# Splitting an early weight gather into three groups, a weight load into halves, and starting a cache gather behind later blocks, in a four-layer kernel

## The chip, the cores and the metric

The kernel runs on the eight cores of one Trainium2 chip. Each core takes four of the 32 sequences and works on them alone; the cores share nothing but the chip's memory. The metric is the device time in microseconds (us) of the slowest core.

## What is computed

Four residual layers, one after the other, on 32 sequences of 32 tokens of 512 numbers, all in float32:

```python
x = x + L0(x)   # (x @ B[ids].T) @ A[ids].T, rank 16, one of 8 adapters for each sequence
x = x + L1(x)   # x @ weight[ids].T: one of 16 full 512 x 512 weights for each sequence
x = x + L2(x)   # x @ W.T + 0.5 * (x @ lora_A[ids]) @ lora_B_w.T, rank 32
x = x + L3(x)   # attention:
# q, k, v = x @ Wq.T (32 heads of 128), x @ Wk.T, x @ Wv.T (8 heads of 128)
# q, k: root-mean-square norm times q_norm_w, k_norm_w, then rotary embedding
# keys and values: 512 cached ones of the sequence (masked by its length), then the 32 new ones
# softmax over the keys, times the values, times Wo (512 x 4096)
```

## The kernel before, in words

A core holds its 4 x 32 = 128 tokens as the 128 columns of `x_t`, in four chunks `kc` of 128 inputs. The trace leaves numbers out of names: `x_t` stands for `x_t` and `x3_t`, `w` for `w2`, `l_tok` for `l1_tok`, `in_l_w` for each layer's weights.

**Layers 0 to 2** run once. Layer 1 (the experts) needs a whole weight for each of the four sequences, 1 MB each: POOL gathers them by indirect DMA into `w_exp` (line 348). It does so in two groups: first chunks 0 to 2 of the four sequences (four gathers of 768 KB, semaphore `exp_in[0]`), then chunk 3 (four of 256 KB, `exp_in[1]`). PE waits for the first group ahead of chunk 0 and for the second ahead of chunk 3 (lines 881 to 888), then tells `l1_done`. ACT copies the result, PE turns it, DVE adds it. Layer 2 multiplies by `w2a`, then by `w2` in two halves of the outputs `h` (lines 904 to 914). `w2` is one DMA of 1 MB that SP issues after waiting for `exp_in[0]` (lines 294 and 295). The norm vectors (`norm_w`, 128 KB) were issued by SP before that wait; DVE reads them for its rotary tables (lines 676 to 683).

**Projections.** Twelve weight blocks `m` of 1 MB (two of K, two of V, eight of Q) come in over SP's queue: blocks 0 to 3 into `w_in`, 4 to 7 into `w_more`, 8 to 11 into `w_in` again (lines 305 to 320). SP waits for `l1_done` ahead of block 4, and for the projection that frees the place ahead of blocks 8 to 11. PE takes block after block (`project`, line 917); in between it turns normed blocks (`turn_qk`), and from block 10 on it also turns cached keys (`turn_k`) and computes scores.

**Attention.** 32 units `s` (sequence and K head). For each, PE turns keys, ACT and DVE split them into a high and a low part, PE computes scores, DVE adds the mask and finds the extreme (`reduce`), ACT takes exponentials, DVE normalises, PE turns the probabilities and multiplies by the values. The orders of every engine are written out by hand. ACT's for units 3 to 6 is the loop at line 565; `o_high` (line 523) takes the high part of a finished group of four units.

**Gathers of the caches.** K of sequence 0 comes in two gathers of 1 MB (`k_pairs`), which POOL issues when block 4 and block 6 have landed (lines 381 to 384); PE waits for both ahead of `turn_k(0)`. All later K and V gathers move 2 MB each and hang on attention's progress.

Indirect gathers of POOL and loads of SP are two queues that share the core's 16 DMA engines.

Of the kernel before, what the change touches and what calls it, by code (L numbers as in the profile page):

```python
# [19 lines left out]
P = 128  # L20
B_ALL, S, DM = 32, 32, 512
B = B_ALL // NCORES
T = B * S
KC = DM // P
# [10 lines left out]
KB, VB, QB, OB = 2, 2, 8, 8  # L35
# [7 lines left out]
R2, N2 = 32, 5  # L43
# [34 lines left out]
def build(nc, a, out):  # L78
    with ExitStack() as ctx:
        def sb(name, shape, dt=F32):  # L80
            return ctx.enter_context(nc.sbuf_tensor(name, [P] + shape, dt))

        def sem(name):
            return ctx.enter_context(nc.semaphore(name))

        x_t, x3_t = sb("x_t", [KC, T]), sb("x3_t", [KC, T])
# [32 lines left out]
        def place(name, shape, dt=F32):  # L119
            t = nc.alloc_sbuf_tensor_at(name, [P] + shape, dt, offset=at[0])  # L120
            size = mybir.dt.size(dt)
            for n in shape:
                size *= n
            at[0] += -(-size // 32) * 32
            return t
# [7 lines left out]
        attn_end = at[0]  # L133
        at[0] = early
        w0b, w0a = place("w0b", [KC, P]), place("w0a", [DM])
        w2, w2a, w2b = place("w2", [KC, DM]), place("w2a", [KC, N2 * R2]), place("w2b", [DM])
        l1_tok = place("l1_tok", [DM])
        at[0] = max(at[0], attn_end)

# [27 lines left out]
        ps = ctx.enter_context(nc.psum_tensor("ps", [P, 8, 512], F32))  # L167

        L0_LOW, L0_OUT, L1_OUT, L1_TURN, L2_LOW, L2_OUT = 0, 1, 2, (3, 4), 5, (6, 7)
# [11 lines left out]

        ids_in, const_in, x_in, norm_in, numbered = (
            sem("ids_in"), sem("const_in"), sem("x_in"), sem("norm_in"), sem("numbered"))
        w0b_in, w0a_in, w2a_in, w2_in, w2b_in = (
            sem("w0b_in"), sem("w0a_in"), sem("w2a_in"), sem("w2_in"), sem("w2b_in"))
        w2b_copied = sem("w2b_copied")
        exp_in = [sem(f"exp_in{h}") for h in range(2)]
        k_in = [sem(f"k_in{b}") for b in range(B)]
        v_in = [sem(f"v_in{b}") for b in range(B)]
        vn_in = [sem(f"vn_in{b}") for b in range(B)]  # L190
# [29 lines left out]
        def tile(t):  # L220
            return slice(P * t, P * (t + 1))
# [4 lines left out]
        def seq(b):  # L226
            return slice(S * b, S * (b + 1))
# [10 lines left out]
        def block_home(m):  # L238

            return w_more[:, m - WRING] if WRING <= m < 2 * WRING else w_in[:, m % WRING]  # L240

        def block_ready(m):

            if WRING <= m < 2 * WRING:
                return more_ready[m - WRING], 16
            return w_ready[m % WRING], 16 * max(m // WRING, 1)
# [13 lines left out]
        def w_low_ready(eng, c):  # L260
            if on_pool[c]:
                eng.wait_ge(w_lo_pool, sum(on_pool[:c + 1]))
            else:
                eng.wait_ge(w_lo_dve, c + 1 - sum(on_pool[:c + 1]))
# [18 lines left out]
        @block.sync  # L283
        def _(sp):
            sp.dma_start(ids[:], a["ids"]).then_inc(ids_in, 16)
            sp.dma_start(x_t[:], a["x_t"]).then_inc(x_in, 16)
            sp.dma_start(w0b[:], a["l0_b"]).then_inc(w0b_in, 16)
            sp.dma_start(w0a[:], a["l0_a"]).then_inc(w0a_in, 16)

            sp.dma_start(w2b[0:R2], a["l2_b"]).then_inc(w2b_in, 16)  # L290
            sp.dma_start(w2a[:], a["l2_a"]).then_inc(w2a_in, 16)
            sp.dma_start(norm_w[:], a["norms"]).then_inc(norm_in, 16)

            sp.wait_ge(exp_in[0], 16 * B)
            sp.dma_start(w2[:], a["l2_w"]).then_inc(w2_in, 16)

            def load_new_values(b):
                if b >= 2:

                    sp.wait_ge(group_done, HK // GROUP * (b - 1))  # L300
                for u in range(GROUP):
                    sp.dma_start(v_new[seq(u), b % 2, :, u],
                                 v_tok[seq(b)].rearrange("p (g u d) -> p g u d", u=GROUP, d=HD)[:, :, u]).then_inc(vn_in[b], 16)

            for m in range(NPRO + OB):
                if m == WRING:

                    sp.wait_ge(l1_done, 1)
                elif NPRO <= m < NPRO + WRING:

                    sp.wait_ge(pv_done, (HK // 2, HK - 1, SPLIT_FROM - 3, SPLIT_FROM - 1)[m - NPRO])
                old = m - (WRING if m >= NPRO else 2 * WRING)
                if 0 <= old < NPRO:

                    sp.wait_ge(proj_done, old + 1)
                elif old >= NPRO:

                    for c in range(KC * (old - NPRO + 1) - 2, KC * (old - NPRO + 1)):
                        w_low_ready(sp, c)
                sp.dma_start(block_home(m), a["l3_w"][m]).then_inc(block_ready(m)[0], 16)  # L320
                if m == NPRO - 1:
                    sp.wait_ge(v_padded, 1)
                    sp.wait_ge(v_copied, VB)
                    sp.wait_ge(proj_done, NPRO - 1)
                    load_new_values(0)
                    load_new_values(1)
                if m == NPRO + 1:
                    load_new_values(2)
                    load_new_values(3)

            for h in range(2):
                cols = slice(DM // 2 * h, DM // 2 * (h + 1))
                sp.wait_ge(y_copied, h + 1)
                sp.dma_start(out[:, cols], out_sb[:, cols]).then_inc(out_stored, 16)
            sp.wait_ge(out_stored, 32)
# [3 lines left out]
        def _(pool):  # L339
# [3 lines left out]
            nc.gpsimd.iota(positions[:], pattern=[[1, VCH], [VCH, P]], base=0, channel_multiplier=0).then_inc(numbered, 1)  # L343
            pool.wait_ge(idx_ready, 1)

            for h, (kcs, table) in enumerate(((slice(0, KC - 1), "l1_w"), (slice(KC - 1, KC), "l1_w_last"))):
                for b in range(B):
                    gather(w_exp[:, b, kcs].rearrange("p k n -> p (k n)"), a[table], e_idx[:, b:b + 1], exp_in[h])
            nc.gpsimd.memset(v_new[:].rearrange("p b g u d -> p (b g u d)"), 0.0).then_inc(v_padded, 1)
# [28 lines left out]
            pool.wait_ge(l1_done, 1)  # L378

            pool.wait_ge(idx_ready, 3)  # L380
            for h, m in enumerate((KB + VB, KB + VB + 2)):

                pool.wait_ge(*block_ready(m))
                gather(k_buf[0][:, 2 * h:2 * h + 2].rearrange("p c n -> p (c n)"), a["k_pairs"], k0_idx[:, h:h + 1], k_in[0])
# [48 lines left out]
        def _(act):  # L433
# [66 lines left out]
            def exponentials(s):  # L500
                act.wait_ge(max_done, s + 1)
                if s >= 2:

                    act.wait_ge(p_turned, s - 1)
                nc.scalar.activation(pr[:, s % 2, 0:KEYS], sm[:, s % 2], ACT.Exp,  # L505
                                     bias=sm_min[:, s % 2:s % 2 + 1], scale=-1.0,
                                     accum_out=row_sum[:, s % 2:s % 2 + 1]).then_inc(exp_done, 1)
# [8 lines left out]
            def copy_new(g):  # L516

                act.wait_ge(new_turned, g + 1)
                if g >= 2:
                    act.wait_ge(group_done, g - 1)  # L520
                nc.scalar.copy(pt_new[:, g % 2], ps[:, PT_B, 0:P]).then_inc(new_copied, 1)
# [43 lines left out]
            for s in range(3, DEEP):  # L565
                split_k_high(s + 1)
                if s == 3:
                    store_qk(8)
                elif s == 6:
                    store_qk(9)  # L570
                copy_pt(s - 2)
                if s - 2 == GROUP - 1:
                    copy_new(0)
                if s - 3 == GROUP - 1:
                    o_high(0)
                exponentials(s)
            split_k_high(DEEP + 1)
            for s in range(DEEP, UNITS + 3):
                if s + 2 < UNITS:
# [276 lines left out]
        def _(pe):  # L856
            def mm(o, lhsT, rhs, start, stop):
                return nc.tensor.matmul(o, lhsT, rhs, start=start, stop=stop)  # L858
# [20 lines left out]

            pe.wait_ge(l0_added, 1)  # L880
            for kc in range(KC):
                if kc == 0:
                    pe.wait_ge(exp_in[0], 16 * B)
                elif kc == KC - 1:
                    pe.wait_ge(exp_in[1], 16 * B)
                for b in range(B):
                    ins = mm(ps[seq(b), L1_OUT], x_t[:, kc, seq(b)], w_exp[:, b, kc], kc == 0, kc == KC - 1)
            ins.then_inc(l1_done, 1)
# [12 lines left out]
            for kc in range(KC):  # L901
                ins = mm(ps[R2 * kc:R2 * (kc + 1), L2_LOW, T:2 * T], w2a[:, kc, P:N2 * R2], x_t[:, kc], True, True)
            ins.then_inc(l2_low_done, 1)
            pe.wait_ge(w2_in, 16)
            for h in range(2):
                for n in range(2):
                    for kc in range(KC):

                        mm(ps[:, L2_OUT[h], tile(n)], w2[:, kc, tile(2 * h + n)], x_t[:, kc], n == 0 and kc == 0, False)
                pe.wait_ge(w2b_copied, 1)  # L910
                pe.wait_ge(l2_masked, 1)
                for n in range(2):
                    ins = mm(ps[:, L2_OUT[h], tile(n)], w2b[:, tile(2 * h + n)], low[:], False, n == 1)
                ins.then_inc(l2_done, 1)
# [240 lines left out]
```

## Time and profile before

| | us |
|---|---|
| median of 3 runs | 201.48 (200.87 to 201.54) |
| the profiled execution | 201.86 |
| its span on the slowest core (5) | 200.1 |
| spans of the eight cores | 197.4 to 200.1 |
| PE, DVE, ACT, POOL busy, core 5 | 179.1, 129.9, 110.5, 58.9 |
| moved by DMA, core 5 | 45.41 MB, 227 GB/s over the span |

The profile shows one execution on its slowest core, core 5. Its span runs from the first to the last instruction; 1.8 us of the execution lie outside. The layers 0 to 2 take the first 34 us, the projections run to about 82 us, attention to about 173 us, and the output projection (begun at 169 us) closes. PE is busy 90% of the span, but the share is not the same everywhere: in the first 20 us it mostly waits, and from 104 us on it does not pause. Starts and lengths of PE's rows are in us; a float32 matmul appears as two records, a matmul of two high and low parts as one.

### The profile page before, as it was taken

Reading aid. Unit: us, or ns where it says so; the run is one execution under the profiler, and the core shown is the slowest. Engines: PE = TensorE matmul, PEld = TensorE weight load, DVE = VectorE, ACT = ScalarE, POOL = GpSimd, SP = SyncE. Lnnn points to the kernel's source line nnn. Section 1 sums busy time; section 2 is a strip of 40 time slices with the busy share of each in tenths; the row PEclk is TensorE's granted clock in tenths of the full one; section 3 lists DMA queues with packets and bytes.
Section 4 is the critical chain, followed back from the end, with each engine's and each line's share of the span. In section 5 each row is a group of like instructions: output and inputs, shape, how many; then the busy total and the mean of one; then the engine's idle time right before and its main releaser. Section 6 shows DMA issues by size and latency. Waiting matters only on the chain.

```text
span 200.1 us, 3409 instructions; the slowest of 8 cores (197.4 to 200.1 us)
## 1 busy us (share of the span) xinstructions
PE 179.1 (90%) x1132; PEld 147.1 (74%) x1132; DVE 129.9 (65%) x349; ACT 110.5 (55%) x291; POOL 58.9 (29%) x118
## 2 busy tenths in 40 slices
PE   2530989999998999899999999999999999999993
PEld 2430248444443456589989999999999999999993
DVE  2053024191399789999888887979788786057770
ACT  2006010352456577788677677767877666258751
POOL 3780000001113244470311453441456540002220
PEclk9999999999999999999999999999999999999999
DMA  6999899999999928999798899608425924006601
GB/s 72 288 321 327 229 313 310 324 308 347 318 324 328 360 106 246 264 356 240 270 313 282 285 324 211 242 0 276 175 72 170 367 54 183 0 3 208 211 0 52
DMA packets 7856, 45.41 MB, mean 227 GB/s; under 512 B 1152, under 2 KB 2688, under 8 KB 4000
## 3 DMA queue, kind: packets, MB, share of 16 engines
q1 hardware_dynamic: 5504, 24.13, 37.6%
q0 software_dynamic: 2192, 20.97, 32.9%
q8 instruction: 9, 0.15, 0.3%
q10 hardware_dynamic: 144, 0.10, 0.2%
q14 instruction: 7, 0.06, 0.1%
HBM read 44.41 MB, written 0.26 MB: 223 GB/s over the span
## 4 chain that ended last, share of the span: by engine, by line
PE 52%; DVE 2%; ACT 1%; issue 1%; POOL 1%; ACTq 0%
PE ps L858 39%; PE ps L999 6%; PE ps L972 5%; DVE sm L749 1%; PE ps L1006 0%; DVE k_lo L790 0%; POOL r_cos L279 0%; ACT pr L505 0%; POOL r_cos L280 0%; DVE r_out L727 0%; DVE r_sin L697 0%; DVE r_cos L697 0%; ACT k_hi L498 0%; PE ps L953 0%; ACT r_out L595 0%
## 5 line engine op out<-in xcount | busy, mean ns | idle before, releaser
L858 PE MATMUL ps<-pt,v_buf 128*128 128x128 f32 x256 | 33.8, 275 | 0.0
L858 PEld LDWEIGHTS ps<-pt,v_buf 128*128 128x128 f32 x256 | 31.2, 192 | 0.0
L858 PE MATMUL ps<-w_in,x_t 128*128 128x512 f32 x64 | 29.1, 594 | 0.9 <-DMA w_in<-in_l_w 0.9
L505 ACT ACTIVATE pr<-sm,sm_min 128x544 f32<-128x544 f32 x32 | 24.0, 749 | 5.3 <-DVE sm_min L749 5.2
L498 ACT CAST k_hi<-ps 128x512 fp32r<-128x512 f32 x32 | 18.6, 584 | 13.3 <-PE ps L972 13.3
L273 POOL TENSOR_TENSOR w_lo<-w_in,w_hi 128x512 fp32r<-128x512 f32 x11 | 14.5, 1322 | 38.5 <-ACT w_hi L537 27.8
L749 DVE CUSTOM_DVE_ANT_0 sm<-ps,mask 128x544 f32<-128x544 f32 x32 | 23.1, 721 | 2.8 <-issue 1.9
L790 DVE TENSOR_TENSOR k_lo<-ps,k_hi 128x512 fp32r<-128x512 f32 x32 | 22.0, 689 | 3.9 <-ACT k_hi L498 3.9
L465 ACT ACTIVATE sq_out<-ps 128x128 f32<-128x128 f32 x40 | 11.1, 277 | 22.8 <-PE ps L858 21.8
L858 PE MATMUL ps<-k_hi,qo_hi 128*128 128x288 f32 x64 | 21.7, 338 | 1.6 <-DVE sm_min L749 1.5
L858 PEld LDWEIGHTS ps<-w_in,x_t 128*128 128x128 f32 x64 | 11.5, 190 | 12.7 <-issue 11.0
L514 ACT COPY pt<-ps 128x512 f32<-128x512 f32 x32 | 18.2, 570 | 3.4 <-PE ps L999 3.4
L999 PE MATMUL ps<-consts_sb,pr 128*128 128x128 f32 x128 | 19.4, 274 | 0.0
L972 PE MATMUL ps<-consts_sb,k_buf 128*128 128x128 f32 x128 | 19.0, 272 | 0.0
L858 PE MATMUL ps<-k_hi,qo_lo 128*128 128x288 f32 x64 | 18.4, 287 | 0.0
L858 PE MATMUL ps<-k_lo,qo_hi 128*128 128x288 f32 x64 | 18.3, 287 | 0.0
L766 DVE TENSOR_SCALAR pr<-pr,row_inv 128x512 f32<-128x512 f32 x32 | 15.9, 496 | 0.0
L972 PEld LDWEIGHTS ps<-consts_sb,k_buf 128*128 128x128 f32 x128 | 14.7, 140 | 1.1 <-DVE k_lo L790 0.6
L273 DVE TENSOR_TENSOR w_lo<-w_in,w_hi 128x512 fp32r<-128x512 f32 x21 | 13.4, 693 | 2.9 <-ACT w_hi L537 2.9
L999 PEld LDWEIGHTS ps<-consts_sb,pr 128*128 128x128 f32 x128 | 14.7, 141 | 0.6 <-DVE pr L766 0.2
L537 ACT CAST w_hi<-w_in 128x512 fp32r<-128x512 f32 x24 | 13.1, 617 | 3.5 <-PE ps L858 3.5
L858 PE MATMUL ps<-w_more,x_t 128*128 128x512 f32 x32 | 14.4, 592 | 0.0
(106 smaller groups left out, 335.0 us busy)
## 6 DMA issues: line engine op xcount, KB each, us to landing
w_in<-in_l_w SPq DMA_DIRECT2D x16, 1024.0 KB, 11.4
w_more<-in_l_w SPq DMA_DIRECT2D x4, 1024.0 KB, 22.5
w<-in_l_w SPq DMA_DIRECT2D x1, 1024.0 KB, 8.2
v_new<-v_tok SPq DMA_DIRECT2D x16, 32.0 KB, 10.0
w2a<-in_l_a SPq DMA_DIRECT2D x1, 320.0 KB, 6.6
x_t<-in_x_t SPq DMA_DIRECT2D x1, 256.0 KB, 4.5
w0b<-in_l_b SPq DMA_DIRECT2D x1, 256.0 KB, 5.5
w0a<-in_l_a SPq DMA_DIRECT2D x1, 256.0 KB, 6.0
```

What stands on the lines that cost most here:

```text
L273: ops.tensor_tensor(w_lo[:, q % 2, chunk(part)], w_in[:, (NPRO + q) % WRING, chunk(part)], w_hi[:, q % 2, chunk(part)].bitcast(F32), ALU.s ...
L465: nc.scalar.activation(sq_out[:], ps[:, PROJ[m], tile(h)], ACT.Square, accum_out=stat[:, n % 2, SQ, h:h + 1]).then_inc(sq_done, 1)
L498: nc.scalar.copy(k_hi[:, s % 2, 0:L], ps[:, KT_BANK[s]]).then_inc(k_hi_done, 1)
L505: nc.scalar.activation(pr[:, s % 2, 0:KEYS], sm[:, s % 2], ACT.Exp, bias=sm_min[:, s % 2:s % 2 + 1], scale=-1.0, accum_out=row_sum[:, s % ...
L514: nc.scalar.copy(pt[:, s % 2], ps[:, PT_A]).then_inc(pt_copied, 1)
L537: nc.scalar.copy(w_hi[:, q % 2, chunk(part)], w_in[:, m % WRING, chunk(part)]).then_inc(w_hi_done, 1)
L749: nc.vector.tensor_tensor_reduce(out=sm[:, p], in0=ps[:, 0:2].rearrange("p b n -> p (b n)")[:, SC:SC + KEYS], in1=mask[:, b % 2], scale=-S ...
L766: nc.vector.tensor_scalar(pr[:, p, 0:L], pr[:, p, 0:L], row_inv[:, p:p + 1], None, ALU.mult).then_inc(p_normed, 1)
L790: nc.vector.tensor_tensor(k_lo[:, s % 2, 0:L], ps[:, KT_BANK[s]], k_hi[:, s % 2, 0:L].bitcast(F32), ALU.subtract).then_inc(k_lo_done, 1)
L858: return nc.tensor.matmul(o, lhsT, rhs, start=start, stop=stop)
L972: ins = nc.tensor.transpose(ps[:, KT_BANK[s], tile(c)], k_buf[b][:, c, tile(k)], ident)
L999: ins = nc.tensor.transpose(ps[:, PT_A, tile(c)], pr[:, s % 2, tile(c)], ident)
```

## The change

Five things change, and no arithmetic with them.

1. The experts' gathers come in three groups: chunks 0 and 1 of the four sequences (four of 512 KB, `exp_in[0]`), chunk 2 (four of 256 KB, `exp_in[1]`), chunk 3 (four of 256 KB, `exp_in[2]`). PE waits ahead of chunks 0, 2 and 3.
2. `w2` is laid out and loaded in two halves of the outputs, 512 KB each, with a semaphore for each; PE waits for each ahead of its own half.
3. SP waits for `exp_in[1]`, now the second of three groups, ahead of `w2`, and issues `norm_w` behind both halves.
4. K of sequence 0 is gathered when blocks 6 and 7 have landed, not 4 and 6.
5. On ACT, in the loop over units 3 to 6, the exponentials of a unit stand ahead of `o_high`.

```diff
-        w2, w2a, w2b = place("w2", [KC, DM]), place("w2a", [KC, N2 * R2]), place("w2b", [DM])
+        w2, w2a, w2b = place("w2", [2, KC, DM // 2]), place("w2a", [KC, N2 * R2]), place("w2b", [DM])
...
             sp.dma_start(w2b[0:R2], a["l2_b"]).then_inc(w2b_in, 16)
             sp.dma_start(w2a[:], a["l2_a"]).then_inc(w2a_in, 16)
+            sp.wait_ge(exp_in[1], 16 * B)
+            for h in range(2):
+                sp.dma_start(w2[:, h], a["l2_w"][h]).then_inc(w2_in[h], 16)
             sp.dma_start(norm_w[:], a["norms"]).then_inc(norm_in, 16)
-
-            sp.wait_ge(exp_in[0], 16 * B)
-            sp.dma_start(w2[:], a["l2_w"]).then_inc(w2_in, 16)
...
-            for h, (kcs, table) in enumerate(((slice(0, KC - 1), "l1_w"), (slice(KC - 1, KC), "l1_w_last"))):
+            for h, (kcs, table) in enumerate(((slice(0, 2), "l1_w"), (slice(2, 3), "l1_w_third"), (slice(3, 4), "l1_w_last"))):
                 for b in range(B):
                     gather(w_exp[:, b, kcs].rearrange("p k n -> p (k n)"), a[table], e_idx[:, b:b + 1], exp_in[h])
...
-            for h, m in enumerate((KB + VB, KB + VB + 2)):
+            for h, m in enumerate((6, 7)):
...
                     copy_new(0)
+                exponentials(s)
                 if s - 3 == GROUP - 1:
                     o_high(0)
-                exponentials(s)
...
             for kc in range(KC):
-                if kc == 0:
-                    pe.wait_ge(exp_in[0], 16 * B)
-                elif kc == KC - 1:
-                    pe.wait_ge(exp_in[1], 16 * B)
+                if kc != 1:
+                    pe.wait_ge(exp_in[max(kc - 1, 0)], 16 * B)
...
-            pe.wait_ge(w2_in, 16)
             for h in range(2):
+                pe.wait_ge(w2_in[h], 16)
```

POOL's queue from the experts' gathers to the first new keys, before (-) and after (+), with the semaphores that each row waits for (`more_ready0`, `2`, `3` say that blocks 4, 6, 7 have landed; `128x512` is 128 rows of 512 numbers):

```order
-L341 DMA w_exp<-in_l_w,e_idx 128x1536 [waits idx_ready]
-L341 DMA w_exp<-in_l_w,e_idx 128x1536 x3
+L341 DMA w_exp<-in_l_w,e_idx 128x1024 [waits idx_ready]
+L341 DMA w_exp<-in_l_w,e_idx 128x1024 x3
+L341 DMA w_exp<-in_l_w_third,e_idx 128x512 x4
 L341 DMA w_exp<-in_l_w_last,e_idx 128x512 x4
 L349 MEMSET v_new 128x2048
-L341 DMA k_buf_61<-in_k_pairs,k_idx 128x2048 [waits idx_ready,more_ready0,l1_done]
-L341 DMA k_buf_61<-in_k_pairs,k_idx 128x2048 [waits more_ready2]
+L341 DMA k_buf_61<-in_k_pairs,k_idx 128x2048 [waits idx_ready,more_ready2,l1_done]
+L341 DMA k_buf_61<-in_k_pairs,k_idx 128x2048 [waits more_ready3]
 L374 COPY k_hi<-kn_hi 128x32 [waits kn_lo_done]
```

Four gathers have been added, so that the last one stands behind eleven others and no longer behind seven; both gathers of K wait for a later block.

SP's queue from the small early loads to the first blocks (`w_57` is `w2`):

```order
 L290 DMA w2b<-in_l_b 32x512
 L291 DMA w2a<-in_l_a 128x640
-L292 DMA norm_w<-in_norms 128x256
-L295 DMA w_57<-in_l_w 128x2048 [waits exp_in0]
+L294 DMA w_57<-in_l_w 128x1024 [waits exp_in1]
+L294 DMA w_57<-in_l_w 128x1024
+L295 DMA norm_w<-in_norms 128x256
 L320 DMA w_in<-in_l_w 128x2048 x4
```

The norm vectors have moved behind the wait and behind both halves; the blocks now stand behind three loads that follow the wait, where one stood before.

ACT's queue at unit 6, where the first group of four units ends (L505 is the exponentials, L526 is `o_high`, L498 the high part of the next keys):

```order
 L489 CAST qo_hi<-ps 128x512
 L514 COPY pt<-ps 128x512
+L505 ACTIVATE pr,row_sum<-sm,sm_min 128x544
 L526 CAST qo_hi<-ps 128x4x128
-L505 ACTIVATE pr,row_sum<-sm,sm_min 128x544
 L498 CAST k_hi<-ps 128x512 x2
```

The exponentials have moved ahead of `o_high`, which leaves `o_high` next to the split of the keys.

## Rows read from the trace of the kernel before

**Rows 1.** Spans and granted clock of three cores.

```profile
core 0: 197.4 us, clock 0.997
core 1: 200.0 us, clock 1.000
...
core 5: 200.1 us, clock 0.998
```

**Rows 2.** Timeline, PE, core 5: start, length, line, operation, count, [idle before <-releaser].

```profile
20.45 5.88 PE L858 MATMUL ps<-w_exp,x_t 128*32 128x512 f32 x32 [8.53 <-DMA w_exp<-in_l_w,e_idx]
...
27.93 1.48 PE L858 MATMUL ps<-x_t,w2a 128*128 128x128 f32 x16 [0.40 <-DVE x_t L646]
29.34 2.05 PE L858 MATMUL ps<-x_t,w 128*128 128x128 f32 x16
...
33.91 13.90 PE L858 MATMUL ps<-w_in,x_t 128*128 128x512 f32 x32
```

**Rows 3.** Timeline, PE, the experts' matmuls on core 0, then core 1.

```profile
19.27 5.11 PE L858 MATMUL ps<-w_exp,x_t 128*32 128x512 f32 x32 [7.77 <-DMA w_exp<-in_l_w,e_idx]
...
20.84 6.14 PE L858 MATMUL ps<-w_exp,x_t 128*32 128x512 f32 x32 [9.82 <-DMA w_exp<-in_l_w,e_idx]
```

**Rows 4.** Timeline, PE's weight loads in the experts, core 5.

```profile
23.84 0.22 PEld L858 LDWEIGHTS ps<-w_exp,x_t 128*32 128x32 f32 x4 [0.63 <-issue]
24.69 0.22 PEld L858 LDWEIGHTS ps<-w_exp,x_t 128*32 128x32 f32 x4 [0.63 <-issue]
25.29 0.13 PEld L858 LDWEIGHTS ps<-w_exp,x_t 128*32 128x32 f32 x4 [0.37 <-issue]
```

**Rows 5.** Timeline, POOL, core 5: the fourth of eight gathers, and the eighth.

```profile
7.76 0.94 POOL L341 DMA_INDIRECT w_exp<-in_l_w,e_idx  x1 [0.27 <-issue]
...
12.66 0.97 POOL L341 DMA_INDIRECT w_exp<-in_l_w_last,e_idx  x1 [0.27 <-issue]
```

**Rows 6.** Tile view of w_exp: from issue to landing, fourth gather, then the eighth.

```profile
DMA to landing us min/median/max: 12.5/12.5/12.5
...
DMA to landing us min/median/max: 10.3/10.3/10.3
```

**Rows 7.** Stretch 18 to 20: busy PE, PEld, DVE, ACT, POOL; clock; DMA share, GB/s.

```profile
18.00:20.00 2.00, 0.00 (x0) 0.00 (x0) 0.00 (x0) 1.96 (x4) 0.00 (x0) 1.00 0.93 313
```

**Rows 8.** Tile view: w2 (issued at 20.33), then block 0 (issued at 20.70).

```profile
DMA to landing us min/median/max: 8.2/8.2/8.2
...
DMA to landing us min/median/max: 10.8/10.8/10.8
```

**Rows 9.** Timeline, POOL: K's two gathers; then a V gather's time to landing.

```profile
45.67 0.96 POOL L341 DMA_INDIRECT k_buf<-in_k_pairs,k_idx  x1 [30.22 <-DMA w_more<-in_l_w]
...
51.13 0.95 POOL L341 DMA_INDIRECT k_buf<-in_k_pairs,k_idx  x1 [4.50 <-DMA w_more<-in_l_w]
...
DMA to landing us min/median/max: 11.6/11.6/11.6
```

**Rows 10.** Tile view: K's second gather; then block 9, issued at 40.98.

```profile
DMA to landing us min/median/max: 13.9/13.9/13.9
...
DMA to landing us min/median/max: 26.6/26.6/26.6
```

**Rows 11.** Timeline, PE, core 5: blocks 8 and 9, and the first keys turned.

```profile
64.88 1.98 PE L858 MATMUL ps<-w_in,x_t 128*128 128x512 f32 x4 [0.88 <-DMA w_in<-in_l_w]
...
67.14 3.60 PE L858 MATMUL ps<-w_in,x_t 128*128 128x512 f32 x8
...
72.73 0.60 PE L972 MATMUL ps<-consts_sb,k_buf 128*128 128x128 f32 x4
```

**Rows 12.** Timeline, core 5: ACT at unit 6, then PE's next wait.

```profile
99.13 0.59 ACT L526 CAST qo_hi<-ps 128x512 fp32r<-128x512 f32 x1 [1.17 <-PE ps L858]
99.61 0.76 ACT L505 ACTIVATE pr<-sm,sm_min 128x544 f32<-128x544 f32 x1
...
102.44 0.37 PE L858 MATMUL ps<-k_hi,qo_hi 128*128 128x288 f32 x1 [0.41 <-DVE sm_min L749]
```

More of the change, by code:

```diff
@@ L183, in build @@
             sem("ids_in"), sem("const_in"), sem("x_in"), sem("norm_in"), sem("numbered"))
-        w0b_in, w0a_in, w2a_in, w2_in, w2b_in = (
-            sem("w0b_in"), sem("w0a_in"), sem("w2a_in"), sem("w2_in"), sem("w2b_in"))
+        w0b_in, w0a_in, w2a_in, w2b_in = sem("w0b_in"), sem("w0a_in"), sem("w2a_in"), sem("w2b_in")
+        w2_in = [sem(f"w2_in{h}") for h in range(2)]
         w2b_copied = sem("w2b_copied")
-        exp_in = [sem(f"exp_in{h}") for h in range(2)]
+        exp_in = [sem(f"exp_in{h}") for h in range(3)]
         k_in = [sem(f"k_in{b}") for b in range(B)]
@@ L903, in _ @@
             ins.then_inc(l2_low_done, 1)
-            pe.wait_ge(w2_in, 16)
             for h in range(2):
+                pe.wait_ge(w2_in[h], 16)
                 for n in range(2):
                     for kc in range(KC):
-                        mm(ps[:, L2_OUT[h], tile(n)], w2[:, kc, tile(2 * h + n)], x_t[:, kc], n == 0 and kc == 0, False)
+                        mm(ps[:, L2_OUT[h], tile(n)], w2[:, h, kc, tile(n)], x_t[:, kc], n == 0 and kc == 0, False)
                 pe.wait_ge(w2b_copied, 1)
@@ L1121 @@
         "l0_a": np.asarray(L0_cond_A).transpose(0, 2, 1).reshape(N0 * R0, DM),
-        "l1_w": l1_w[:, :, :KC - 1].reshape(-1, (KC - 1) * DM), "l1_w_last": l1_w[:, :, KC - 1].reshape(-1, DM),
-        "l2_w": fold(L2_cond_W),
+        "l1_w": l1_w[:, :, :2].reshape(-1, 2 * DM), "l1_w_third": l1_w[:, :, 2].reshape(-1, DM), "l1_w_last": l1_w[:, :, KC - 1].reshape(-1, DM),
+        "l2_w": fold(L2_cond_W).reshape(P, KC, 2, DM // 2).transpose(2, 0, 1, 3),
         "l2_a": fold(lora_a.transpose(0, 2, 1).reshape(N2 * R2, DM)),
```

## The prediction

> **What bounds the kernel now.** I read the spans of the cores first, then PE's timeline from the start, then the times to landing of the loads that PE waits for. The chain that the page prints reaches back only into attention, so the first 80 us have to be read from these.
>
> On core 5 the experts' matmuls start at 20.45, after 8.53 us of idle time that ends with a gather, and take 5.88 us, to 26.33 [rows 2]. They end at 24.38 on core 0 and at 26.98 on core 1 [rows 3]. Taken from the spans of 200.1, 197.4 and 200.0 us [rows 1], that leaves 173.8, 173.0 and 173.0 us: after the experts each core needs the same time, so the end of the experts' stage decides a core's span. Core 5 has 0.7 us more, and one wait explains it: its block 8 lands late and costs PE 0.88 us [rows 11], of which 0.2 must come back later. So three things bound the kernel: the landing of the experts' weights, the landing of the projection blocks, and behind both a run of PE work that only moves as a whole.
>
> The experts' stage is slow for two reasons. Its matmuls wait for 3 MB at once: the fourth gather lands at 7.76 + 12.5 = 20.3 [rows 5, 6]. And they run at two paces: the last groups of four weight loads stand 0.85 us apart, then 0.60 [rows 4]; from the last load at 25.29 to the end at 26.33 there are two groups of matmuls, 1.04 us. Eight such groups, two for each chunk with the four sequences side by side, fill the 5.88 us. The slow pace, twice the fast one, is what an engine shows that has been idle for 8.53 us; the two fit the clock's levels of 1.2 and 2.4 GHz, though the printed clock reads 1.00 there.
>
> **Part 1, the experts in three groups.** The bytes are the same, less the 128 KB of the norm vectors that now come later: 0.13 MB at 313 GB/s is 0.4 us [rows 7]. The engines' share is 0.93 there, so landing is a matter of the queue, and bytes in order land when they did. The first 2 MB, two thirds of what had landed at 20.3, should be there at about 17. Chunks 0 and 1 then take four slow groups, 3.4 us, to about 20.5; chunk 2 has landed by 19.9 (20.3 less 0.4) and takes 1.7 us at most, to 22.2. So PE waits for chunk 3 alone. Today its last gather lands at 12.66 + 10.3 = 23.0 [rows 5, 6], unnoticed, since PE gets to it at 24.7. The lower bound of the new landing is 22.6. The upper one comes from POOL: four gathers in rows 5 take 4.9 us, so the last is issued at 12.66 + 4.9 = 17.5. A V gather of 2 MB into idle engines lands 11.6 us after issue [rows 9], 6.7 of them for its bytes at 313 GB/s, so one of 256 KB needs about 4.9 + 0.8 = 5.7 us: 23.2, and 23.5 with `w2` beside it. I take 22.9, nearer to the queue's bound because the engines are busy. Chunk 3 then takes 0.1 us to wake and 1.05 at the fast pace: the experts end at 24.05 instead of 26.33, **a gain of 2.3 us on core 5**. The bounds are 2.6 (landing at 22.6) and 0.8 (landing at 23.5, slow pace, 1.9 us). For core 1 I take 24.35, 0.3 later, as its stage starts 0.4 later than core 5's today: 2.6 us. Core 0, early today, can hardly gain.
>
> Here a page speaks against the change. The Trainium skill, "DMA: Bandwidth & Descriptors", "Rules for kernel authors", asks for 1 MB and more per DMA, and its "Anatomy of one DMA" puts about 2 us of fixed cost on each; four more gathers would by that cost up to 8 us if nothing overlapped, and the sum would come out some 5 us slower. The trace disagrees as long as the queue is full: the engines' share was 0.93 with eight gathers in flight.
>
> **Part 2, layer 2.** All of it follows the experts: PE asks for `w2` at 29.34 [rows 2], so now at about 27.0, and for its second half at 29.4. Today the whole lands at 20.33 + 8.2 = 28.5 [rows 8]. The first half needs half the bytes and is issued at about 19.9; between 24 and 26.5 is my estimate, with 28.1 as the end from above. So the halves keep a wait of up to 1 us away, and I count nothing. SP issues two loads more ahead of block 0; its queue is full, so this costs nothing. The norm vectors land behind the second half, about 28.5 to 29; their tables are DVE work beside PE's second half of layer 2, with some 1 us of cover; without it the price is 0 to 0.5 us. Block 0 lands at 20.70 + 10.8 = 31.5 [rows 8], with the same bytes ahead of it as before; PE asked for it at 33.91 [rows 2] and will ask at 31.6. That is tight but met.
>
> **Part 3, K behind blocks 6 and 7.** K's gathers were issued at 45.67 and 51.13, when blocks 4 and 6 had landed [rows 9], and shared the engines with blocks 7 and 8. Now the first goes out at about 50.7 and the second about 3.4 us later (1.05 MB at 313 GB/s), at 54.1. By the time block 8 lands, the engines have to move blocks 7, 8 and one gather, not two: 3.15 MB from 50.7 on is 10.1 us, so 60.8 at the latest. PE asked for block 8 at 64.0 and will at 61.7: the wait of 0.88 is gone, worth **0.65 us on core 5** and nothing on core 1. What is late next is block 9. Today it lands at 40.98 + 26.6 = 67.6 [rows 10]. With everything moved ahead of it 5.25 MB take 16.8 us, to 67.5; if the second gather is half served by then, 65.0 to 66. PE starts it at 68.86 today, four records into the last row of rows 11, and then at 68.86 - 0.88 - 2.3 = 65.7. The new wait is between 0 and 1.8 us; two queues that share evenly put it near the lower end, and I take **0.3 us lost**. The keys: issued at 54.1 and 13.9 us under way [rows 10], they are in by 68.0; PE turns them at 72.73 [rows 11], then at about 69.5. POOL has nothing queued behind the two gathers before the first new keys, so its wait holds nobody up.
>
> **Part 4, the exponentials ahead of `o_high`.** At unit 6 ACT waits 1.17 us for the group's matmuls before `o_high`, and the exponentials behind it start at 99.61; later PE waits 0.41 us on DVE [rows 12]. In the new order the exponentials run in ACT's idle time, and the split of the next keys moves up by their length, 0.76. PE's wait of 0.41 is what can be won: **0.4 us**, between 0 and 0.76. After that PE doesn't pause, so every gain reaches the end.
>
> **The sum.** Core 5: 2.3 + 0.65 + 0.4 - 0.3 = 3.05, to 197.05. Core 1: 2.6 + 0.4 - 0.3 = 2.7, to 197.3. Core 0: about 0.4, to 197.0. The slowest span goes from 200.1 to 197.3, 2.8 us. The profiled execution took 201.86 for its 200.1, so it would read 199.1; off the median of 201.48 it is **198.7 us**.
>
> **The rivals.**
>
> *The clock falls between the groups.* PE now works in bursts: 5 us, a wait of about 1, one chunk, then layer 2. If the wait brings the slow pace back, chunk 3 takes 1.9 instead of 1.05, and layer 2, some 6 us of PE work from 26.8 to 33.9, runs slowly until the pace rises; today the rise took 4.2 us or more (20.45 to the load at 24.69, rows 2 and 4), so up to 2.1 us more. The gain shrinks by 0.85 to 3.0: 199.6 to 201.7. Against it: after its wait of 0.88 us PE's four records of block 8 took 1.98 us, nearly the steady pace (8 in 3.60) [rows 11]. For it: nothing in the trace shows a wait of 1 to 2 us after so short a burst. The Trainium skill, "TensorE: Matmul & The Clock Gate", "HAM oscillation", tells of a kernel whose short bursts between DMA waits began cold each time; by that this rival is what to expect.
>
> *Landing is a latency, not a queue* (slower than before). The eighth gather took 10.3 us, and the four small ones all took about as long. If the last gather takes 10.3 from its new issue at 17.5, it lands at 27.8, the experts end at 28.95, 2.6 later, and with 0.65 and 0.4 gained core 5 loses about 1.6; core 1 would lose about 2: 203.5. It decides from a landing of about 26. Against it stands the share of 0.93: a queue that is served without a pause.
>
> *The transfers take the gain back.* If block 9 or the keys come at the upper ends above, 1.8 us are lost, not 0.3: 200.2. The change then hardly moves the end, although the experts do what they should.
>
> **How the numbers follow.** Forecast 0.70, clock 0.13, transfers 0.10, latency 0.07. The forecast's own terms (0.8 to 2.6 for the experts, 0 to 0.76 for ACT, 0 to 0.65 for block 8) reach from 197.9 to 200.2. The range takes the transfers and the better half of the clock's case in: 197.7 to 200.5. A measurement of this kernel tells about 0.5% apart, here 1 us: faster means below 200.47. To faster go nearly all of the forecast, the transfers, and half of the clock's case, 0.85; to within 0.5% 0.08; to slower the latency, 0.07.
>
> **What would show it.** Right: the experts' first matmuls at 17 to 18, their end near 24, the last two groups of weight loads about 0.43 apart; no wait ahead of block 8; PE's wait of 0.41 at unit 8's scores gone; the same 173 us, less about 0.4, from the experts' end to the span's end. Wrong: a landing of the last gather past 24, groups 0.85 apart after it, a wait ahead of `w2` or block 0, or a wait of over 0.5 us ahead of block 9 or the first turned keys.

## The result and the profile after

| | before | after |
|---|---|---|
| median, us | 201.3 (7 runs) | 203.17 (7 runs) |
| after : before | | 1.0093, 95% interval 1.0073 to 1.0112 |
| the profiled execution, us | 201.86 | 203.17 |
| its slowest span, us | 200.1 (core 5) | 201.4 (core 7) |

The forecast was 198.7 (197.7 to 200.5), faster. The kernel became **slower**, by 0.9%. Two of the four batches of runs below (e1 to e4, e13 to e15) ran on chips on which the cores of every kernel were granted 0.92 to 0.98 of the clock (before's time there: 209.2 and 209.0), so of those kernels only rows up to block 0 are read.

The spans of the cores after, to hold against [rows 1]:

```profile
core 0: 196.1 us, clock 1.000
core 1: 200.4 us, clock 0.973
core 2: 196.3 us, clock 0.999
core 3: 196.2 us, clock 1.000
core 4: 196.4 us, clock 0.999
core 5: 195.4 us, clock 1.000
core 6: 198.7 us, clock 0.983
core 7: 201.4 us, clock 0.975
```

Five cores are at 195.4 to 196.4, better than the 197.3 that I forecast for the slowest. Three are not, and each of the three has lost clock. The metric is the slowest core, so these three decide. PE's timeline (start, length, line, operation, count, [idle before <-releaser]) on a core of the first kind, core 5, answers to [rows 2]:

```profile
15.77 4.42 PE L858 MATMUL ps<-w_exp,x_t 128*32 128x512 f32 x24 [4.40 <-DMA w_exp<-in_l_w,e_idx]
21.83 1.06 PE L858 MATMUL ps<-w_exp,x_t 128*32 128x512 f32 x8 [1.64 <-DMA w_exp<-in_l_w_last,e_idx]
...
24.50 1.49 PE L858 MATMUL ps<-x_t,w2a 128*128 128x128 f32 x16 [0.40 <-DVE x_t L646]
25.91 2.05 PE L858 MATMUL ps<-x_t,w 128*128 128x128 f32 x16
...
30.48 13.92 PE L858 MATMUL ps<-w_in,x_t 128*128 128x512 f32 x32
```

The experts end at 21.83 + 1.06 = 22.9, and 172.5 us later the span ends (173.0 before, on cores without a wait ahead of block 8). The same view of core 7:

```profile
16.05 4.21 PE L858 MATMUL ps<-w_exp,x_t 128*32 128x512 f32 x24 [4.49 <-DMA w_exp<-in_l_w,e_idx]
25.01 1.93 PE L858 MATMUL ps<-w_exp,x_t 128*32 128x512 f32 x8 [4.75 <-DMA w_exp<-in_l_w_last,e_idx]
...
28.79 2.63 PE L858 MATMUL ps<-x_t,w2a 128*128 128x128 f32 x16 [0.25 <-DVE x_t L646]
31.36 2.65 PE L858 MATMUL ps<-x_t,w 128*128 128x128 f32 x16
...
36.53 8.75 PE L858 MATMUL ps<-w_in,x_t 128*128 128x512 f32 x20
```

PE waits 4.75 us for chunk 3, not 1.64, and then the same eight matmuls take 1.93 us, not 1.06, `w2a` 2.63, not 1.49, the first half of `w2` 2.65, not 2.05. The windows of core 7 (busy PE, PEld, DVE, ACT, POOL; then the granted clock; DMA share, GB/s), then one of core 5, say why:

```profile
16.00:20.00 4.00, 3.95 (x24) 0.86 (x24) 0.00 (x0) 1.54 (x3) 3.46 (x4) 1.00 1.00 346
20.00:22.00 2.00, 0.26 (x4) 0.00 (x0) 0.00 (x0) 0.00 (x0) 0.37 (x1) 1.00 0.45 111
22.00:25.00 3.00, 0.00 (x0) 0.00 (x0) 0.00 (x0) 0.00 (x0) 0.00 (x0) 0.57 0.94 264
25.00:27.00 2.00, 1.93 (x8) 0.20 (x8) 0.00 (x0) 0.00 (x0) 0.00 (x0) 0.50 0.93 251
27.00:32.00 5.00, 4.32 (x23) 3.34 (x24) 1.27 (x4) 0.65 (x2) 0.00 (x0) 0.50 0.98 313
32.00:36.00 4.00, 4.00 (x35) 4.00 (x35) 1.79 (x10) 0.00 (x0) 0.00 (x0) 0.92 1.02 338
```

```profile
25.00:27.00 2.00, 2.00 (x23) 1.68 (x22) 0.90 (x4) 0.00 (x0) 0.00 (x0) 1.00 0.94 317
```

On core 7 the clock falls to its lower level, 1.2 GHz, while PE waits, and stays there through chunk 3 and half of layer 2; on core 5 it never falls. Three numbers make up each slow core's loss, all from PE's timeline:

| core | wait for chunk 3 | chunk 3 starts | takes | end of experts to block 0 | span |
|---|---|---|---|---|---|
| 5 | 1.64 | 21.83 | 1.06 | 7.59 | 195.4 |
| 6 | 3.21 | 23.18 | 1.94 | 8.75 | 198.7 |
| 1 | 3.26 | 23.32 | 1.94 | 10.27 | 200.4 |
| 7 | 4.75 | 25.01 | 1.93 | 9.59 | 201.4 |

Core 7 against core 5: 3.18 for the start, 0.87 for the pace of chunk 3, 2.00 for layer 2, together 6.05; the spans differ by 6.0. With the pace kept, by this sum, core 7 would have ended at 25.01 + 1.06 + 172.5 = 198.6, and core 1 at 196.9. So the late landing alone would still have been a gain; the clock turned it into a loss.

Two more rows of core 5 answer to [rows 11] and [rows 12]: blocks 8 and 9 on PE, then `o_high` on ACT at unit 6.

```profile
60.44 1.88 PE L858 MATMUL ps<-w_in,x_t 128*128 128x512 f32 x4
...
63.08 3.60 PE L858 MATMUL ps<-w_in,x_t 128*128 128x512 f32 x8
```

```profile
93.80 0.76 ACT L505 ACTIVATE pr<-sm,sm_min 128x544 f32<-128x544 f32 x1
...
95.09 0.59 ACT L526 CAST qo_hi<-ps 128x512 fp32r<-128x512 f32 x1 [0.44 <-PE ps L858]
```

No wait stands ahead of blocks 8 and 9, and the exponentials run in what was ACT's idle time: it waits 0.44 for the group, not 1.17.

### The profile page after: what moved, and what is told of

It reads as the page before. It is cut to its first block, busy times and chain, and to the rows that moved or that the text cites. A ratio compares the mean times of both kernels' runs of the same rounds, so it can differ in the third digit from the quotient of the medians.

```text
span 201.4 us, 3414 instructions; the slowest of 8 cores (195.4 to 201.4 us)
## 1 busy us (share of the span) xinstructions
PE 181.2 (90%) x1132; PEld 148.4 (74%) x1132; DVE 128.1 (64%) x349; ACT 110.7 (55%) x291; POOL 62.7 (31%) x122
## 4 chain that ended last, share of the span: by engine, by line
PE 53%; DVE 2%; POOL 1%; issue 0%; ACT 0%; ACTq 0%
PE ps L858 40%; PE ps L997 7%; PE ps L970 6%; PE ps L1004 0%; POOL r_cos L279 0%; POOL r_cos L280 0%; DVE k_lo L790 0%; DVE r_out L727 0%; DVE sm L749 0%; DVE r_sin L697 0%; DVE r_cos L697 0%; PE ps L951 0%; ACT r_out L595 0%; ACTq L79 0%; DVE pr_new L765 0%
## 5 line engine op out<-in xcount | busy, mean ns | idle before, releaser
L505 ACT ACTIVATE pr<-sm,sm_min 128x544 f32<-128x544 f32 x32 | 24.0, 751 | 4.7 <-DVE sm_min L749 4.7
L498 ACT CAST k_hi<-ps 128x512 fp32r<-128x512 f32 x32 | 18.7, 584 | 13.8 <-PE ps L970 13.8
L374 POOL CAST k_hi<-kn_hi 128x32 fp32r<-128x32 f32 x32 | 7.1, 222 | 23.6 <-PE ps L858 14.6
## 6 DMA issues: line engine op xcount, KB each, us to landing
w_more<-in_l_w SPq DMA_DIRECT2D x4, 1024.0 KB, 21.5
```

The source lines that it names most:

```text
L498: nc.scalar.copy(k_hi[:, s % 2, 0:L], ps[:, KT_BANK[s]]).then_inc(k_hi_done, 1)
```

## The experiments

The theory after the result: **the clock falls in the wait** between chunks 2 and 3, where that is long, and takes back more than the earlier start gives. Rivals: the late transfers alone cost the time; the K gathers or ACT's order cost it. A second question is why the last gather lands late on some cores. `keep_warm(n)` is a function of the kernel that runs `n` throw-away matmuls (two records each) into a bank that nothing reads. The medians of the two batches that are read only up to block 0 were 209.39 (e1), 210.36 (e2), 208.45 (e3) and 208.59 (e4) beside 209.21 for the kernel before, and 210.77 (e13), 208.64 (e14) and 208.0 (e15) beside 209.01; the times expected for these runs can't be held against them.

### Throw-away work in the wait: e1 and e14 (twelve), e5 and e15 (six)

```diff
+                if kc == KC - 1:
+                    keep_warm(6)     # 12 in e1 and e14
                 if kc != 1:
                     pe.wait_ge(exp_in[max(kc - 1, 0)], 16 * B)
```

e1:

> The changed kernel with twelve throw-away matmuls (128 x 128 identity) on PE between chunk 2 and chunk 3, so that PE is busy for about 2.7 us of the wait. Clock theory (the wait ahead of chunk 3 lets TensorE fall to the slow pace on some cores; those cores set the time): chunk 3 takes about 1.1 us on nearly every core, layer 2 runs at the fast pace, no core's span is over 199.5 unless its last gather lands past 25, and the median is 199 to 201. Landing theory (the late last gather alone makes it slow): the landing stays where it is and so does the median, 203. Cost theory (the throw-away matmuls stand in the way on cores where the gather was early): the early cores get up to 2 us later, 196 to 198.

e5:

> The changed kernel with six throw-away matmuls between chunk 2 and chunk 3 (about 1.5 us), half of the first trial's twelve, which held the pace on seven of eight cores but lasted 1 to 2 us longer than the wait. Clock theory: chunk 3 takes 1.06 us on every core whose last gather lands within about 1.5 us of the throw-away work's end, 1.9 on the others; the typical core's experts end near 23.5, and the time falls below the changed kernel's by 1 to 3 us, at or under that of the kernel before. Landing theory: the same time as the changed kernel.

e14:

> The changed kernel with twelve throw-away matmuls (about 2.9 us at the fast pace) between chunks 2 and 3. Theory that the wait costs the pace: chunk 3 takes 1.06 on all cores or all but one, layer 2 follows the experts by 3.0 us, every core's span is the experts' end plus 172.5; but the work outlasts the wait on the early cores by 1 to 2 us, so the slowest core is set by experts' ends of 24 to 26: 199.5 to 201. Rival, that the late transfers alone cost the time: 203, as without the throw-away work.

e15:

> The changed kernel with six throw-away matmuls (about 1.5 us) between chunks 2 and 3, as run before at 199.35. Theory that the wait costs the pace: waits left after the work stay below 2 us on most cores, 199 to 200.5; a run in which one core's last gather lands past 24.5 leaves a wait of over 2 us, the slow pace on that core, and 202 to 203. Rival, that the earlier 199.35 was that run's luck: 203, as the changed kernel.

**Measured.** e5: **199.35** (8 runs, 198.79 to 203.09), 0.9925 of before (0.9881 to 0.9969). On all eight cores chunk 3 took 1.06 to 1.07, block 0 followed the experts' end by 7.6 us (7.58 to 7.61), and the spans were 195.6 to 197.6. The slowest was core 4, whose last gather landed as late as 24.1; its timeline, then its windows:

```profile
16.37 5.30 PE L858 MATMUL ps<-w_exp,x_t 128*32 128x512 f32 x24 [5.25 <-DMA w_exp<-in_l_w,e_idx]
21.61 1.60 PE L858 MATMUL ps<-consts_sb 128*128 128x128 f32 x12
24.09 1.07 PE L858 MATMUL ps<-w_exp,x_t 128*32 128x512 f32 x8 [0.88 <-DMA w_exp<-in_l_w_last,e_idx]
```

```profile
22.00:25.00 3.00, 2.12 (x19) 1.18 (x18) 0.00 (x0) 0.00 (x0) 0.00 (x0) 1.00 1.00 298
25.00:27.00 2.00, 1.11 (x10) 0.67 (x7) 0.75 (x2) 0.65 (x2) 0.00 (x0) 1.00 1.02 300
```

The gather is later than on cores 1 and 6 of the changed kernel, the work in between does nothing but fill, and the clock stays at 1.00. In e14 chunk 3 took 1.06 to 1.07 on all cores, with no wait left; in e15 too, where one core still waited 1.71 us for a gather that landed at 24.86, and where block 0 kept cores 1 and 4 waiting for 2.21 and 1.17 us. e1 has the exception that fits the theory: on core 2 the gather came so late that 2.64 us of wait were left behind the work, and the pace was lost.

```profile
20.47 2.94 PE L858 MATMUL ps<-consts_sb 128*128 128x128 f32 x24
26.06 1.79 PE L858 MATMUL ps<-w_exp,x_t 128*32 128x512 f32 x8 [2.64 <-DMA w_exp<-in_l_w_last,e_idx]
```

**What follows.** Filling the wait alone, with every transfer where the change put it, takes 4.1 us off the 203.47 of the changed kernel in the same batch (e8) and turns the loss into a gain. The rival of late transfers alone falls. Twelve were too many: on the cores whose gather was early the work outlasted the wait, by up to 2.8 us (e14, core 6: landing 22.11, chunk 3 at 24.88). Six don't always fill it: in e5's highest run, 203.09, core 6 was granted 0.981 of the clock and ended at 201.3, the other seven at 196.0 to 197.4. The interval above leaves that run out.

### The change again: e8

> The changed kernel itself, for a second profile and times beside the others. Clock theory: again some of the eight cores, and other ones than in the first profile, show a wait of over 2 us ahead of chunk 3, take 1.9 us for it and end 3 to 5 us behind the cores that do not; the ratio to the kernel before is about 1.009. If one core is bound to be slow by its place, it is cores 1, 6 and 7 again.

**Measured.** 203.47 (12 runs), 1.0097 of before (1.0067 to 1.0127). Two other cores were slow this time, in the spans of the cores:

```profile
core 4: 196.5 us, clock 1.000
core 5: 200.7 us, clock 0.983
core 6: 201.4 us, clock 0.973
```

Core 5 had waited 3.17 us (chunk 3 took 1.83), core 6 3.92 us (1.93); the other six 0.08 to 1.85 us, and took 1.06 to 1.07. **What follows.** Which cores are hit changes from execution to execution; that some are does not, as the medians of the two show.

### Two groups again: e3 and e7

Only the experts' grouping is undone, and with it SP's wait ahead of `w2`, which is for the first of two groups again; `w2` in halves, the norm vectors, K and ACT stay as changed.

```diff
-            sp.wait_ge(exp_in[1], 16 * B)
+            sp.wait_ge(exp_in[0], 16 * B)
...
-            for h, (kcs, table) in enumerate(((slice(0, 2), "l1_w"), (slice(2, 3), "l1_w_third"), (slice(3, 4), "l1_w_last"))):
+            for h, (kcs, table) in enumerate(((slice(0, KC - 1), "l1_w"), (slice(KC - 1, KC), "l1_w_last"))):
...
```

e3:

> The changed kernel with the experts gathered in two groups again (chunks 0 to 2, then 3) and w2 behind the first group; w2 in halves, the norm vectors behind, K behind blocks 6 and 7 and the order on ACT stay. Clock theory: no wait ahead of chunk 3, no slow core, and only the small terms are left: 0.65 on cores that waited ahead of block 8, 0.4 on ACT, so the median is 200.2 to 200.8. If instead another part of the change makes it slow, the median stays near 203.

e7:

> The same kernel as the first two-group trial (only the gathers and the wait ahead of w2 are put back), timed again beside the others on one chip. Clock theory: 0.4 to 1 us below the kernel before (ratio 0.995 to 0.998), and clearly below the changed kernel. Other theory (something else in the change is slow): as slow as the changed kernel.

**Measured.** e7: **200.03** (199.78 to 200.5), 0.9939 of before (0.9916 to 0.9961). No wait inside the experts, which end at 24.2 to 25.6; block 0 follows 7.6 us later on every core; spans 196.8 to 198.0, on each core the experts' end plus 172.5. The row of the slowest, core 1:

```profile
19.59 6.04 PE L858 MATMUL ps<-w_exp,x_t 128*32 128x512 f32 x32 [7.96 <-DMA w_exp<-in_l_w,e_idx]
```

**What follows.** The loss sits in the grouping (with the wait ahead of `w2` that goes with it), and the rest of the change gains 0.6%. The experts start some 3 us later than in the changed kernel, but run through, end at 25.6 at the latest, where its latest core ended them at 26.9, and leave the pace to layer 2.

### K alone and ACT's order alone: e11 and e12

```diff
-            for h, m in enumerate((KB + VB, KB + VB + 2)):
+            for h, m in enumerate((6, 7)):      # e11, on the kernel before
```

e12 moves the one line of `exponentials(s)` on the kernel before.

e11:

> The kernel before with one edit: K of sequence 0 is gathered behind blocks 6 and 7. My term: the wait ahead of block 8 (0.4 to 0.9 us on some cores) goes, no new one ahead of block 9 as PE is not earlier, so 0 to 0.65 us, median 200.6 to 201.3. Rival: block 9 or the keys come late, 0.3 to 1.8 us slower.

e12:

> The kernel before with one edit: the exponentials ahead of o_high in ACT's loop over units 3 to 6. My term: PE's wait of 0.41 us ahead of the scores of unit 8 goes, 0.4 us on every core, median 200.8. Rival: the wait is filled by another and nothing changes.

**Measured.** e11: 202.12, 0.9993 (0.997 to 1.0016). e12: 201.4, 0.9971 (0.9948 to 0.9995). The start of block 8 on core 4, in e12 and then in e11:

```profile
64.28 1.98 PE L858 MATMUL ps<-w_in,x_t 128*128 128x512 f32 x4 [0.62 <-DMA w_in<-in_l_w]
```

```profile
63.80 1.88 PE L858 MATMUL ps<-w_in,x_t 128*128 128x512 f32 x4
```

**What follows.** Gathering K later does take the wait away, on all cores of e11; but in e12, without it, only cores 1, 4 and 6 had one (0.19, 0.62, 0.38), not the slowest. So it moves the time by nothing that this measures. ACT's order shows between the experts' end and the span's end: 172.4 to 172.6 us on seven cores of e12 (172.8 on core 4), 173.05 to 173.1 in e11, whose ACT keeps the old order. That is 0.5 us, and the ratio agrees.

### Later or smaller transfers beside the last gather: e2 and e13, e10

```diff
-            sp.wait_ge(exp_in[1], 16 * B)
+            sp.wait_ge(exp_in[2], 16 * B)       # e2 and e13: w2 behind the third group
```

e10 has two groups of two chunks each, `w2` behind the second, the rest as changed.

e2:

> The changed kernel with SP waiting for the third group of gathers, not the second, ahead of w2. Contention theory (w2, issued at 19 while the last gather is under way, makes that gather late on some cores): the last gather lands by 22.3 on every core, the wait ahead of chunk 3 stays under 2 us, no core falls to the slow pace, and the median is 198.5 to 200; w2's first half lands about 2.5 us later, which may cost up to 1 us ahead of layer 2. Issue theory (the twelfth gather is late because POOL issues it late): landings and the median stay, 203.

e13:

> The changed kernel, but SP waits for the third group of gathers, not the second, before it issues w2. If w2's load beside the last gather makes it land late, the last gather lands by 23.4 on every core and no core waits over 2 us between chunks 2 and 3; chunk 3 takes 1.06 on nearly all cores. w2 and block 0 are then late by 0 to 4 us, as the earlier run of the same kernel showed (7.8 to 11.8 us from the experts' end to block 0, not 7.58), so the time is 200.5 to 203. If the late landing has another source, one to three cores wait 3 us or more again, chunk 3 takes 1.8 to 1.9 there, and the time is above 203.

e10:

> The changed kernel with two groups of four gathers of 512 KB: chunks 0 and 1, then 2 and 3, and w2 behind the second group. Eight gathers, so POOL issues the last at 12.7 as before, and nothing competes with it; PE still has to wait between the groups. Clock theory: the second group lands near 22, PE waits about 2.5 to 3 us after chunk 1 (end near 19.5) on every core, and chunks 2 and 3 then run at the slow pace on most cores, 3.6 us to an end near 25.7, with layer 2 slow behind it. Issue theory (the harm comes from the twelve gathers and the late issue alone): the pace holds and the experts end near 24. The time itself carries the later w2, 1 to 3 us, and is read with that.

**Measured.** With `w2` held back PE could start chunk 3 by 23.4 on all 16 cores of e2 and e13, and no wait for it was over 1.6 us. Chunk 3 took 1.06 to 1.07 on 15 of them (on two of these, core 6 in each run, the pace went right behind it: `w2a` took 2.63). But `w2` and block 0 came late, as on core 3 of e13:

```profile
28.16 2.05 PE L858 MATMUL ps<-x_t,w 128*128 128x128 f32 x16 [0.72 <-DMA w<-in_l_w]
...
34.70 3.70 PE L858 MATMUL ps<-w_in,x_t 128*128 128x512 f32 x8 [1.56 <-DMA w_in<-in_l_w]
```

e10 took 203.37, 1.0062 of before (1.0036 to 1.0088). Its first two chunks ran wholly at the slow pace (3.64 us on seven cores); chunks 2 and 3 took 3.13 to 3.64 us on five cores and 1.92 to 2.38 on three. Core 0, then core 4:

```profile
17.85 3.64 PE L858 MATMUL ps<-w_exp,x_t 128*32 128x512 f32 x16 [7.94 <-DMA w_exp<-in_l_w,e_idx]
23.61 1.92 PE L858 MATMUL ps<-w_exp,x_t 128*32 128x512 f32 x16 [2.11 <-DMA w_exp<-in_l_w_last,e_idx]
```

```profile
18.20 3.64 PE L858 MATMUL ps<-w_exp,x_t 128*32 128x512 f32 x16 [6.48 <-DMA w_exp<-in_l_w,e_idx]
23.56 3.64 PE L858 MATMUL ps<-w_exp,x_t 128*32 128x512 f32 x16 [1.72 <-DMA w_exp<-in_l_w_last,e_idx]
```

**What follows.** Core 4 of e10 was slow ahead of its wait and behind it, so it shows no loss in the wait; core 0 gained its pace there (its clock reads 0.50 at 16 to 20, 0.72 at 20 to 23 and 1.00 at 23 to 25). e10 therefore tells of a pace that comes late, not of one that a wait takes. What the other runs show is that the length of the wait alone does not decide: core 0 of e2 lost the pace behind 1.59 us, core 0 of e8 kept it behind 1.85. And a load held back for the gather's sake is paid for behind it. Whether `w2` is what makes the last gather late stays **open**: of the 48 cores of the six runs with `w2` beside it (the changed kernel, e8, e1, e5, e14, e15) six had the gather in only past 24, of the 16 with `w2` held back none; but on core 7 the engines' share had fallen to 0.45, with the gather under way, at 20 to 22, and `w2`'s first packet came only at 21.5.

### A run-up ahead of the experts: e4, e6 and e9

`keep_warm(26)` ahead of chunk 0 in the kernel before (e4), `keep_warm(27)` in e7's kernel (e6, e9), to have chunk 0 at the fast pace.

e4:

> The kernel before with 26 throw-away matmuls between layer 0 and the experts, so that PE is busy from 12 to about 20. It prices the slow pace by itself: if idle time sets the pace, the experts' eight groups stand 0.43 apart and the stage takes about 4 us where it took 5.9, so every core gains 1.5 to 2 us and the median is about 199.5. If the pace belongs to this kind of matmul and not to idle time, the stage still takes 5.9 us and the median stays at 201.3.

e6:

> Two groups of gathers again, with w2 in halves, the norm vectors behind, K behind blocks 6 and 7 and ACT's order kept, and 27 throw-away matmuls between layer 0 and the experts. Clock theory: chunks 0 to 2 run at the fast pace (2.6 us) right from the landing near 19.5, chunk 3 follows within 1 us of them, the experts end at 23 to 24.5 on every core, no core is slow, and the time is 2 to 3 us below the kernel before. If the pace did not hang on the idle time ahead, the experts would take 5.9 us and the time would be that of the two-group kernel.

e9:

> The two-group kernel with 27 throw-away matmuls ahead of the experts, again, for its times: in the first trial the traces of six undisturbed cores ended at 195.8 to 197.0. Clock theory: experts' end at 23 to 24.2 on every core, median 198.3 to 199 (ratio 0.985 to 0.99). Rival: block 0 now lands too late for the earlier PE (it started 0.3 to 0.8 us late on three cores in the first trial) and keeps the median at 199.5 or above.

**Measured.** Two cores of e4; core 0 waited 0.20 behind the run-up, core 3 2.27:

```profile
19.49 3.77 PE L858 MATMUL ps<-w_exp,x_t 128*32 128x512 f32 x32 [0.20 <-DMA w_exp<-in_l_w,e_idx]
...
27.45 2.05 PE L858 MATMUL ps<-x_t,w 128*128 128x128 f32 x16 [1.10 <-DMA w<-in_l_w]
```

```profile
20.85 5.16 PE L858 MATMUL ps<-w_exp,x_t 128*32 128x512 f32 x32 [2.27 <-DMA w_exp<-in_l_w,e_idx]
```

The experts are some 2 us shorter with the run-up, and part of that is lost to a wait for `w2`. A wait behind the run-up can undo it: core 3 lost the pace behind 2.27, but core 7 of e4 kept it behind 2.24 (3.77 for the experts). e6 took 220.96 (7 of 8 runs 220.6 to 221.5, one 198.5), e9 221.48 (5 of 6 at 221.3 to 221.9, one 200.53), and before beside them 201.18 and 201.96. On the six cores of e6 that kept the clock the spans were 195.8 to 197.0, against 196.8 to 198.0 in e7. **What follows.** The fast pace at the start of the experts can be had, and the two runs without the lower clock (198.5 and 200.53) were 2.7 and 1.4 us below before; but 12 of the 14 runs had it, and lost some 20 us. The last section has the rows.

## Why the prediction was wrong, step by step

- **The step that failed** is in part 1: "Chunk 3 then takes 0.1 us to wake and 1.05 at the fast pace: the experts end at 24.05 instead of 26.33". On the cores that set the time PE stood idle for 3.2 to 4.8 us ahead of chunk 3, its clock fell to 1.2 GHz, chunk 3 took 1.93, and layer 2 1.2 to 2.7 us more. I had this as a rival at 0.13, with 0.85 for chunk 3 and up to 2.1 behind it. Its mechanism was right and its price nearly (0.87, then 1.2 to 2.7), its chance was not; the time lies past its 201.7 because the cores that lost the clock are those whose gather was late, and it had 22.9 for that. The Trainium skill, "TensorE: Matmul & The Clock Gate", "HAM oscillation", which the prediction named beside that rival, tells of bursts shorter than the wait for the next load that start cold again; core 7, with 4.21 us of work and a wait of 4.75, agrees. Core 1 started cold too, behind 4.18 us of work and a shorter wait, 3.26, so here the wait need not be the longer of the two.
- **What led to it** is the size of the wait. I let the first group land at about 17, chunk 2 end at up to 22.2 and the last gather land at 22.9, a wait of about 1 us. The first group came earlier, so that PE started at 15.8 to 17.0 and was done with chunk 2 after 4.2 us, at 20.3 on core 7. What I counted as a gain, an earlier start, made the wait longer. And the evidence I set against the rival, the pace after a wait of 0.88 us in [rows 11], was of a wait about a quarter as long, or less.
- **The landing of the last gather**, 22.6 to 23.5 with 22.9 taken: read from PE's start of chunk 3 it was 22.6 to 23.3 on cores 1, 2 and 6, 21.8 to 22.3 on cores 0, 3, 4 and 5, and 25.0 on core 7. The prediction had one number for eight cores, but the slowest follows the latest of eight. The kernel before has such landings too, without showing them: in e12, core 3, the eighth gather came at 24.5, before PE got to it.
- **The rivals of transfers and of latency** did not decide. Layer 2's halves were there, blocks 0 and 8 were not late on the slow cores, and the last gather landed 4.4 to 7.4 us after its issue, not 10.3. On some early cores the transfers do come last, costlessly: core 3 waited 0.34 for the keys (its timeline, below), core 7 of e8 0.76 for block 0.

```profile
69.62 0.66 PE L970 MATMUL ps<-consts_sb,k_buf 128*128 128x128 f32 x4 [0.34 <-DMA k_buf<-in_k_pairs,k_idx]
```

- **Part 3**: the wait ahead of block 8 went, as said; the 0.3 ahead of block 9 did not come. The 0.65 was right for a core that waits, and worth nothing in the time, as e11 shows, since the slowest core is not always one that does.
- **Part 4**: 0.4 forecast, 0.5 measured.
- **The price against the change.** By the Trainium skill, "DMA: Bandwidth & Descriptors", "Anatomy of one DMA", the prediction put an estimate of up to 8 us on the four more gathers, if nothing overlapped. The first group landed earlier than forecast and the DMA share was 1.00 at 16 to 20 on core 7, so the trace goes against that price again. What was late is the end of the queue, on core 7 above all, with a share of 0.45 ahead of it.
- **Chances**: with 0.07 on slower, the forecast stood on one profiled core's landing. The price of the clock case, 2.9 us on core 7, is larger than the whole gain of 2.8, so that one core of eight with a long wait was enough for "slower"; that case had no chance of its own. And the reach of the terms, 197.9 to 200.2, does not come out of the terms named there: 0.8 alone leaves 200.7, and 2.6, 0.76 and 0.65 together leave 197.5. The measured time lies outside either way.

## What to carry to other kernels

When a load is split so that an engine can begin earlier, work out the wait that this opens behind the first part on the *latest* core: work that ran without a break may now run in bursts, and the clock lost in the wait costs the next stage too. If the wait can't be closed, a few throw-away matmuls in it, or starting later and running through, both beat the split itself: 199.35 and 200.03 against 203.47, and 201.18 before, all of one batch, the second with the narrower runs.

## What the runs showed of the hardware

**Slow matmuls at a printed clock of 1.00.** In the changed kernel's window 16 to 20, core 7, shown above, the clock reads 1.00, although the first matmuls there take about 1060 ns each, as they do at 25 to 27 where it reads 0.50; on core 4 of e10 all 32 took the slow pace, 3.64 and 3.64 us, at 1.00 throughout. The trace has no entry of the clock before 18.99 on that core 7 and before 27.27 on that core 4, and a stretch without an entry is printed as 1.00. So a 1.00 at the start of a program does not prove the fast pace, and the 1.00 that the prediction wondered at in the kernel before is of this kind: its first entry on core 5 is at 25.02. The time of one matmul is the safer row: 1060 ns in the slow stretches of core 7, a median of 593 between 19.2 and 20.3.

**Runs with the run-up mostly lost clock for the rest of the program.** In e6 cores 0 and 1 ran at a lower clock nearly to the end, the other six at 1.00. Spans, and then two windows of core 0:

```profile
core 0: 218.8 us, clock 0.862
core 1: 218.7 us, clock 0.860
core 2: 196.1 us, clock 0.999
```

```profile
40.00:80.00 40.00, 40.00 (x100) 18.59 (x99) 24.63 (x63) 18.80 (x79) 8.16 (x13) 0.81 0.73 251
80.00:140.00 60.00, 59.50 (x406) 55.26 (x403) 47.49 (x129) 39.67 (x98) 19.43 (x51) 0.81 0.81 251
```

In e9 it was cores 0, 1, 4 and 5. With the run-up 12 of 14 runs took that much longer. Without it such runs came too, but seldom: 3 of 57 of the kernel before, and 4 of 68 of the changed kernel, e5, e7, e8 and e10 to e12. e4, on another chip, had 1 in 8. The Trainium skill, "TensorE: Matmul & The Clock Gate", "Seeing it yourself", tells of a current limiter that sets a whole die to 13/16 of the clock when three of its cores run dense matmuls. The 0.81 agrees; that two of a die's four cores had it and the other two 1.00 does not. Why it came so often with some seven microseconds of work ahead of the experts, and stayed for most of the program, was not tried.
